# Neighbour coefficients shifted by partition DMAs, PSUM seeded by ScalarE, and spectral mixing with the weights as moving operand

**Profiler page.** How to read it: one execution, slowest core, us unless ns; L and a number is a source line. 1 busy time by engine, 2 the same in 40 slices (tenths; PEclk the granted TensorE clock), 3 DMA queues, 4 the chain that set the end, 5 groups by cost and what they waited for, 6 DMA issues and landing times. The chain is left out here.

```text
span 18333.0 us, 364741 instructions
## 1 busy us (share of the span) xinstructions
PE 17371.5 (95%) x123282; PEld 14584.1 (80%) x123282; DVE 15211.7 (83%) x19973; ACT 7425.5 (41%) x13775; POOL 6747.1 (37%) x3601
## 2 busy tenths in 40 slices
PE   6799999999999999999999999999999999977788
PEld 5688888888888888888888888888888886577766
DVE  7799999999999999999999999999999995100133
ACT  0344444444444444444444444444444442100143
POOL 0344444444444444444444444444444442000011
PEclk9899999999999999999999999999999998855688
DMA  9000000000000000000000000000000003533467
GB/s 294 33 32 32 32 32 32 32 32 32 32 32 32 32 32 32 32 32 32 32 32 32 32 32 32 32 32 32 32 32 32 32 32 114 194 110 110 145 243 272
DMA packets 894536, 1149.57 MB, mean 63 GB/s; under 512 B 38000, under 2 KB 762992, under 8 KB 894192
## 3 DMA queue, kind: packets, MB, share of 16 engines
q1 hardware_dynamic: 857648, 1015.01, 16.7%
q0 software_dynamic: 36864, 134.23, 1.8%
HBM read 880.66 MB, written 268.44 MB: 63 GB/s over the span
## 5 line engine op out<-in xcount | busy, mean ns | idle before, releaser
L493 POOL TENSOR_TENSOR prod_old<-prod_old,co_src 128x512 f32<-128x512 f32 x1537 | 2173.3, 1414 | 3597.7 <-DVE minus_dab L582 2303.2
L886 PE MATMUL cbank<-conv_w,convin 128*128 128x128 f32 x24720 | 3093.7, 275 | 0.0
L886 PEld LDWEIGHTS cbank<-conv_w,convin 128*128 128x128 f32 x24720 | 3003.5, 192 | 39.0 <-issue 1.0
L924 PE MATMUL sum_bank<-mats,prod_c 128*128 128x128 f32 x20504 | 2686.3, 274 | 119.1 <-DVE prod_c L579 119.1
L924 PE MATMUL sum_bank<-mats,prod_w 128*128 128x128 f32 x20504 | 2686.2, 274 | 17.4
L579 DVE TENSOR_TENSOR prod_c<-co_cross,h_bank 128x1020 f32<-128x1020 f32 (+1 forms) x4100 | 2626.0, 681 | 0.0
L804 ACT COPY h_turned<-sum_bank 128x512 f32<-128x512 f32 x2051 | 1200.8, 585 | 3351.1 <-PE sum_bank L924 3351.1
L924 PEld LDWEIGHTS sum_bank<-mats,prod_c 128*128 128x128 f32 x20504 | 2296.5, 141 | 240.0 <-DVE prod_c L579 240.0
L579 DVE TENSOR_TENSOR prod_w<-co_cross,h_bank 128x1024 f32<-128x1024 f32 x2050 | 2483.8, 1212 | 0.0
L924 PEld LDWEIGHTS sum_bank<-mats,prod_w 128*128 128x128 f32 x20504 | 2296.0, 141 | 138.0 <-DVE prod_w L579 137.9
L493 POOL TENSOR_TENSOR s<-x,norm_scale 128x1536 f32<-128x1536 f32 x258 | 889.9, 3449 | 2438.5 <-ACT f L737 1884.2
(11 more groups left out here) (160 smaller groups left out, 29708.3 us busy)
## 6 DMA issues: line engine op xcount, KB each, us to landing
x<-in_x SPq DMA_DIRECT2D x515, 512.0 KB, 4.0
stat_rows<-in_x SPq DMA_DIRECT2D x256, 512.0 KB, 4.9
x_scratch<-x_tile SPq DMA_DIRECT2D x256, 512.0 KB, 2.6
an_rows<-x_scratch SPq DMA_DIRECT2D x256, 512.0 KB, 4.7
wl<-in_L_conv_weights SPq DMA_DIRECT2D x16, 8192.0 KB, 54.6
sy_rows<-x_scratch SPq DMA_DIRECT2D x256, 512.0 KB, 6.1
y<-sy_out POOLq DMA_DIRECT2D x256, 512.0 KB, 6.9
x<-in_x SPq DMA_DIRECT2D x518, 128.0 KB, 3.7
```

What stands on the lines that cost most here:

```text
L493: nc.gpsimd.tensor_tensor(out, a, b, op).then_inc(done, 1)
L886: mm = nc.tensor.matmul(cbank[:, :, :, g4 * CB:(g4 + 1) * CB], convin[:, g, dx:dx + P], conv_w[:, g, dx], start=False, stop=(g4 == NB_ // ...
L924: mm = nc.tensor.matmul(bank[:, h, r], tile[:, r, h * HALF:(h + 1) * HALF], mat(through), is_transpose=True, start=(start and h == 0 and r ...
```

**Old kernel.**

| what | value |
| --- | --- |
| median of 3 runs | 18335.2 us (18333.4 to 18339.71) |
| the profiled execution's own time, and its span | 18334.8 us, 18333.0 us |
| PE busy over the span | 17371.5 us (95%) |
| DVE busy | 15211.7 us (83%) |
| ACT busy | 7425.5 us (41%) |
| POOL busy | 6747.1 us (37%) |
| one load of mixing weights, 8192 KB | 54.6 us from issue to landing (16 of them) |
| convolution matmuls of layer 0, 128 moving columns in f32 | 24720 records, 3093.7 us busy |

**Computes.**

```python
g  = relu(_bn(_dwconv(h, wg),  ...));  g1 = relu(_bn(_dwconv(h, wg1), ...))
gy, gx = _sobel(h)
Dx = 1 / (gy*gy/LAM2 + 1);  Dy = 1 / (gx*gx/LAM2 + 1)
ux = 0.5*(roll(g, 1, axis=2) - roll(g, -1, axis=2))
vy = 0.5*(roll(g1, 1, axis=3) - roll(g1, -1, axis=3))
Ax, Ay, Bx, By, E = g*DT, g1*DT, Dx*DT, Dy*DT, (ux + vy)*DT
D = 1 / (1 + 2*Bx + 2*By)
cm_x, cp_x, cm_y, cp_y = -Ax + 2*Bx, Ax + 2*Bx, -Ay + 2*By, Ay + 2*By
c0 = 1 - 2*Bx - 2*By
for _ in range(5):
    prev = h
    h = D*(c0*h0 - 2*E*h + cm_x*roll(h, 1, axis=2) + cp_x*roll(h, -1, axis=2)
           + cm_y*roll(h, 1, axis=3) + cp_y*roll(h, -1, axis=3))
    h = h + D*(2*DT)*fsrc
    h0 = prev
x = x + relu(_bn(h, ...))                                  # layer 0
x_spec    = einsum('lmt,bctm->bclm', pct*w, rfft(gn(x))*(2*pi/nlon))
out_block = einsum('bilm,iolm->bolm', x_spec, wc)          # the mixing: 32 x 32 modes, 128 x 128 channels
x = x + irfft(einsum('lmt,bclm->bctm', pct, out_spec))*nlon
```

**Patch.** Layer 0. (1) The coefficients for west and east go into one tile `co_cross` and are shifted by DMAs from SBUF to SBUF, of 112, 15 and 1 partitions each; the two permutation matmuls and ScalarE's two copies of their results are gone. (2) ScalarE writes the convolution's bias into `cbank` and one of the three parts of the self term into `kbank`; the matmuls that did it are gone. (3) ScalarE copies `f` into the state's bank, and step 1 reads that. (4) The residual is added by accumulating transposes of `x` onto `turn`, where ScalarE has put the output; VectorE's addition is gone and ScalarE copies the sum.

Mixing and synthesis. The 16 columns of `spec` (and a crossed copy) are the stationary operand, 128 columns of the weights move, two matmuls accumulate; each weight buffer is loaded again when it alone has been read. The result goes to DRAM, and the synthesis loads it with the mode `l` on the partitions; its picking copies and transposes are gone.

```diff
+                def shift(j, p):
+                    for i in range(2):
+                        sp.wait_ge(S["cross_done"], j * 2 + i + 1)
+                        for a, b in ((0, 112), (112, P - 1)):
+                            to, at = (slice(a, b), slice(a + 1, b + 1))[::1 if i == 0 else -1]
+                            sp.dma_start(co_cross[to, W_SLOT(p) + i], co_cross[at, i]).then_inc(shift_loaded[i], 16)
+                        to, at = (slice(P - 1, P), slice(0, 1))[::1 if i == 0 else -1]
+                        sp.dma_start(co_cross[to, W_SLOT(p) + i], co_cross[at, i]).then_inc(shift_loaded[i], 16)
...
                 def products(j, p, k):
...
                     if k == 1:
-                        h = f[p]
-                        dve.wait_ge(S["f_ready"], j + 1)
+                        dve.wait_ge(S["state_ready"], j + 1)
...
-                        dve.wait_ge(S["shifted_ready"], j * 2 + 2)
+                        for i in range(2):
+                            dve.wait_ge(shift_loaded[i], j * 48 + 48)
...
-                def last(j, p):
...
-                    tt(x1_tile[:, :, UR * p:UR * (p + 1)], out_turned[:], turn[:].rearrange("c (h r) w -> c h r w", h=2),
-                       ALU.add, S["x1_added"])
...
+                def state_copy(j, q):
...
+                    nc.scalar.copy(h_bank[q][:], f[q][:]).then_inc(S["state_ready"], 1)
+                def bias_seed(j, h):
...
+                    nc.scalar.copy(cbank[:], conv_bias[:, h]).then_inc(S["bias_set"], 1)
+                def self_seed(j, q):
...
+                    nc.scalar.copy(kbank[:], ab[:, 1, UR * q:UR * (q + 1), 0:NLON]).then_inc(S["self_seeded"], 1)
+                def x1_copy(j, p):
...
+                    nc.scalar.copy(x1_tile[:, :, UR * p:UR * (p + 1)], turn[:].rearrange("c (h r) w -> c h r w", h=2)).then_inc(S["x1_added"], 1)
...
-                def shifted(j, p, i):
-                    act.wait_ge(S["shift_done"], j * 2 + i + 1)
-                    nc.scalar.copy(co[p]["cross"][:, i, 0], kbank[:]).then_inc(S["shifted_ready"], 1)
...
-                        nc.tensor.matmul(cbank[:].rearrange("p k r c -> p (k r c)"), row_pick[:],
-                                         conv_bias[:, h].rearrange("p k r c -> p (k r c)"), start=True, stop=False, skip_group_check=True)
+                        pe.wait_ge(S["bias_set"], j * 2 + h + 1)
...
-                def shift_prev(j, p):
...
-                def shift_next(j, p):
...
                 def turn_x(j, p):
...
-                    pe.wait_ge(S["convin_ready"], j * 2 + 8)
+                    pe.wait_ge(out_ready[p], pair_of(j) * 2 + 2)
...
+                            sp.wait_ge(mixed, (t * 2 + i + 1) * (LL * 2))
+                            sp.dma_start(wl[i][:], w_rows[:, :, bass.ds((t * 2 + 2 + i) * LL, LL), :]).then_inc(w_loaded[i], 16)
...
-                                        mm = nc.tensor.matmul(obank[l][c][:, m].rearrange("p s b -> p (s b)"),
-                                                              wl[i][:, :, l, 2 * m + c], part, start=True, stop=True)
+                                            to = obank[l][c][32 * r:32 * r + SB, q, :]
+                                            nc.tensor.matmul(to, straight[l][:, m].rearrange("p s b -> p (s b)"), wl[i][:, :, l, 2 * m],
+                                                             start=(q == 0), stop=False, skip_group_check=True)
+                                            mm = nc.tensor.matmul(to, crossed[l][:, m].rearrange("p s b -> p (s b)"), wl[i][:, :, l, 2 * m + 1],
+                                                                  start=False, stop=True, skip_group_check=True)
...
+                            pool.dma_start(by_l[s][:, :, c, :], by_l_rows[s, :, :, c, :]).then_inc(by_l_loaded[s], 16)
```

More of the change, by code:

```diff
@@ L332, in _ @@
                         chain(ins)
[L334 to L345, removed]
+                    for h in range(2):
+                        for ro in range(2):
+                            ins = nc.vector.tensor_copy(conv_bias[:, h, :, ro, :], bn_bias[:, 0:2, h * HALF:(h + 1) * HALF])
+                    chain(ins)
                     for b in range(B + 1):
@@ L400, in build @@
             minus_dab = sb("minus_dab", pair_shape)
-            co = [{k: sb(f"co{i}_{k}", [P, 2] + pair_shape[1:] if k == "cross" else unit_shape) for k in
-                   ("cross", "self", "old", "src", "start")} for i in range(2)]
+            co = [{k: sb(f"co{i}_{k}", unit_shape) for k in ("self", "old", "src", "start")} for i in range(2)]
+            co_cross = sb("co_cross", [P, 10, UR, NLON])
             prod_w = [sb(f"prod_w{i}", pair_shape) for i in range(2)]
@@ L421, in build @@
                 relu_done pads_ab sobel_done squares_done v_ready pm_ready ln_done rcp0_ready coef_step
-                old_ready start_ready cross_done self_done shift_done shifted_ready f_ready f_scaled_ready
-                x_turned x1_added x1_stats x1_stored padded mask_ready""".split()
+                old_ready start_ready cross_done self_done f_ready f_scaled_ready
+                x_turned x1_added x1_stats x1_stored padded mask_ready
+                bias_set cbank_open self_seeded state_ready""".split()
             S = {k: sem(k) for k in names}
+            shift_loaded = [sem(f"shift_loaded{i}") for i in range(2)]
             products_done = [sem(f"products_done{i}") for i in range(2)]
@@ L473, in _ @@
                     sp.dma_start(x6[:, a, :], x_rows[:, r:r + a.stop - a.start, :]).then_inc(S["x6_loaded"], 16)
+                shift(0, 0)
+                shift(1, 1)
                 with sp.Fori(0, NG) as t:
@@ L483, in _ @@
                     load6(n, above, below)
+                    shift(t * 2 + 2, 0)
+                    shift(t * 2 + 3, 1)
                     sp.wait_ge(S["x1_added"], t * 2 + 2)
@@ L659, in products @@
                         tt(prod_self[p][:], c["self"][:], h[:], ALU.mult, done)
-                        dve.wait_ge(S["shifted_ready"], j * 2 + 2)
-                    tt(prod_w[p][:], c["cross"][:, :, 0], h[:].unsqueeze(1).broadcast_to(pair_shape), ALU.mult, done)
+                        for i in range(2):
+                            dve.wait_ge(shift_loaded[i], j * 48 + 48)
+                    tt(prod_w[p][:], co_cross[:, W_SLOT(p):W_SLOT(p) + 2], h[:].unsqueeze(1).broadcast_to(pair_shape), ALU.mult, done)
                     if k > 1:
@@ L831, in half @@
                     v_of(j + 2, p)
-                    shifted(j + 1, o, 0)
+                    if previous:
+                        x1_copy(j - 1, o)
+                    state_copy(j + 1, o)
+                    if p == 0:
+                        block_rows(j + 3, o)
                     evacuate(j, p, 3)
-                    shifted(j + 1, o, 1)
+                    if p == 0:
+                        f_copy(j + 3, o)
                     relu(j + 2, p, 1)
+                    bias_seed(j + 3, 0)
+                    square(j + 2, p, 1)
+                    if p == 1:
+                        block_rows(j + 3, o)
                     pads_ab(j + 2, p)
-                    square(j + 2, p, 1)
-                    block_rows(j + 3, o)
+                    self_seed(j + 2, p)
                 nc.scalar.preload_act_table_set("natural_log_exp_and_others")
@@ L853, in _ @@
                     if j == 0:
+                        state_copy(0, 0)
                         f_scale(0, 0)
@@ L895, in sobel, with self_term @@
                                      start=True, stop=True).then_inc(S["sobel_done"], 1)
-                def self_term(j, q, parts=range(3)):
+                def self_term(j, q, parts=range(3), seeded=True):
                     a, b = ab[:, 0, UR * q:UR * (q + 1)], ab[:, 1, UR * q:UR * (q + 1)]
@@ L1000, in half @@
                     sobel(j + 2, p, 1)
+                nc.tensor.matmul(cbank[:].rearrange("p k r c -> p (k r c)"), mat("eye"), conv_bias[:, 0].rearrange("p k r c -> p (k r c)"),
+                                 start=True, stop=True).then_inc(S["cbank_open"], 1)
                 for j in range(2):
@@ L1215, in _ @@
                             for l in range(LL):
-                                pe.wait_ge(mixed_out, (t * 2 + i) * (OUT_STEPS * LL))
-                                for m in range(MODES):
-                                    part = spec[:, bass.ds((t * 2 + i) * LL + l, 1), m, :, :].rearrange("p a s b -> p (a s b)")
-                                    for c in range(2):
-                                        mm = nc.tensor.matmul(obank[l][c][:, m].rearrange("p s b -> p (s b)"),
-                                                              wl[i][:, :, l, 2 * m + c], part, start=True, stop=True)
@@ L1222, in _ @@
-                                mm.then_inc(mixed, 1)
+                                n = (t * 2 + i) * LL + l
+                                pe.wait_ge(turned_in, n * 3 + 3)
+                                for c in range(2):
```

(94 more changed lines are left out.)

190 lines of the change are left out of this document (78 added, 112 removed).

**After the run.** The edit saved 7.3% of the run time.

The kernel with the change takes 16995.1 us (median of four runs, 16979.9 to 16997.3) against 18334.3 us: a ratio of 0.9268, with a 95% interval of 0.9252 to 0.9284. The profiled execution's span is 16991.8 us against 18333.0 us, 1341.2 us less.

| stage | before, us | after, us | less, us |
| --- | --- | --- | --- |
| up to the mixing's first matmul (layer 0 and analysis) | 16110.8 | 15348.9 | 761.9 |
| first to last matmul of the mixing | 1168.0 | 663.9 | 504.1 |
| behind it (mostly the synthesis) | 1054.2 | 979.0 | 75.2 |

A forecast was written before the change was run, and what follows sets the result against it. The prediction took TensorE to bound layer 0, with VectorE close behind and binding after the change. Savings of 930 us in layer 0, 600 in the mixing and 80 in the synthesis took 18335 to 16725 us, range 16400 to 17150.

The forecast's parts named there:

- the 24.6 us forecast: Layer 0: TensorE's busy time left in a half after shedding two shift matmuls, one self-term part and two bias matmuls.
- floor is 26.2 us: Layer 0: VectorE's least time a half, without the 0.68 us addition and tnewton's supposed 0.98 us of waiting.
- the 930 us forecast: Layer 0: total saving claimed, 1.8 us less in each of 514 halves, at 26.9 us a half.
- the 6 us allowed: Layer 0: time claimed for the shift DMAs to land, under VectorE's step 3 and the first products.
- 0.25 us in the forecast: Mixing: time claimed for each of 2048 matmuls at clock 1.00, taken from the convolutions; 512 us in all.
- The synthesis saves 80 us: Synthesis: losing its transposes, which went at the pace of 68.3 us of copies, was claimed to save 80 us.

**Why the time was forecast well, and which steps of the forecast failed.**

The forecast was 16725 us, in a range of 16400 to 17150 us; 16995.1 us was measured against 18334.3 us. The direction was right and each of the three stages gained, but the gain was put 270 us too high: two of the terms were too large, and two mechanisms named for layer 0 were wrong. The main cause of the gain is layer 0, 765 of the 1341 us between the profiled executions. Its round through the engines, once for each "half" (one pass of every engine's loop, one unit of two image rows), went from 28.70 to 27.21 us, because TensorE lost matmuls and because GpSimd no longer blocks one VectorE instruction for long in every second half: in the new kernel, two of the matmuls put back cost 377 us of layer 0, and the long block put back 455 us. The mixing gave 504 us and the synthesis 75 us.

*TensorE bounds layer 0 before, with VectorE close behind.* Right. With VectorE's statistics cut to 8 elements nothing moved (half 28.70 us); with one matmul of TensorE cut from 512 to 8 columns the half fell by 0.22 us, and then VectorE was busy 97.7%. So TensorE's relief alone had little to give; the next limit was at 28.48 us.

*TensorE sheds 3.8 of its 28.4 us a half: 1.03 us for each of three matmuls of 512 columns, 0.38 for each of two bias matmuls.* Too large. These are busy times, and each has a tail that overlaps its neighbour. From one start to the next the kernel before has 0.86 and 0.22 us (its timeline, TensorE alone):

```profile
8009.42 0.38 PE L881 MATMUL cbank<-conv_bias,row_pick 128*128 128x512 bf16 x1
8009.64 1.50 PE L886 MATMUL cbank<-conv_w,convin 128*128 128x128 f32 x12
8010.97 1.02 PE L913 MATMUL kbank<-co_cross,mats 128*128 128x512 f32 x2
8011.83 0.60 PE L924 MATMUL sum_bank<-mats,prod_old 128*128 128x128 f32 x4
```

By these the five matmuls are 3.0 us. TensorE's busy time fell by 2.4 us, from 28.4 to 26.0 us, and not to the 24.6 us forecast; the rest was not followed.

*tnewton, the VectorE instruction behind `pm` in the coefficients, spends 0.98 of its 1.67 us waiting behind ScalarE and TensorE, and this will go.* Its time went to 0.85 us, but this step failed in its mechanism. The trace has its input ready before it starts; it runs beside GpSimd's 3.45 us normalisation and ends 0.56 us after it. With ScalarE's copy of `f`, the unit's normalised input, alone put back to its old place, GpSimd again waited for it, tnewton again took 1.73 us, and the kernel took 17453.5 us, 458 us more. The forecast had no term for the edit that moves this copy, so that this time came out near its number was luck. The Trainium skill, "SBUF — State Buffer", section "SBUF: two separate sides", says that a VectorE instruction with two inputs in SBUF and a GpSimd instruction that reads SBUF lock each other out of a shared port pair, and that the one that starts second blocks until the first ends. The trace agrees: 2.77 us beside GpSimd, 0.68 us without it.

*The bound passes to VectorE, whose floor is 26.2 us; a half takes 26.9 us.* VectorE's busy time is 26.1 us, near the forecast, but in part because two errors cancel. tnewton gave 0.87 us and not 0.98. The first product of step 1, which read `f` in SBUF and now reads the state's bank, gave 0.24 us that the forecast didn't have: it took 1445 ns where the same product of the other steps, and every one of them after the change (1207 ns), took about 1.21 us (kernel before, by form, 5000 to 10000 us):

```profile
L579 DVE TENSOR_TENSOR prod_c<-co_cross,h_bank 128x1020 f32<-128x1020 f32 x697 | 842.4, 1209 | 0.0
...
L579 DVE TENSOR_TENSOR prod_c<-co_cross,f 128x1020 f32<-128x1020 f32 x175 | 252.8, 1445 | 0.0
```

And VectorE's work is not the bound, which cost 0.3 us a half. Cutting VectorE's statistics in the new kernel left the half at 27.22 us, and cutting a TensorE matmul left it at 27.21 us. What sets it is the round from VectorE's products of step 3 (the last that a half does for its own unit) over TensorE's sum, ScalarE's copy, the turn back, the last convolutions, the second Sobel matmul and ScalarE's square of it back to `pm`, the first coefficient instruction of VectorE, in front of which VectorE waits 0.77 us. With the Sobel matmul ahead of the turn back, and no work removed, the half is 26.77 us and the kernel takes 16774.3 us. So layer 0 gave 765 us and not the 930 us forecast.

*The DMAs that shift the coefficients by one partition land in time.* Right: 2.5 us from issue to landing against the 6 us allowed, and VectorE waits for them once, 21.3 us in the whole run. Shifting with the two permutation matmuls again, the new kernel took 17383.8 us, with layer 0 377 us longer. With the 455 us that layer 0 lost when the copy of `f` was put back, that is 832 us, more than the 765 us that it gained from all edits: these are not shares of a sum, but each the price of putting one edit back while the rest stays. What the other edits of layer 0 are worth (bias and self term written by ScalarE, `f` copied into the state's bank, the residual added by TensorE) was not measured one by one.

*The mixing saves 650 us if the clock rises to 1.00, 270 us if not (0.3), 600 us counted.* With the chances given, the two cases come to 0.7 x 650 + 0.3 x 270 = 536 us, not 600, so the sum was 64 us off before anything ran. The clock rose to 1.00, and the stage saved 504 us where that case had 650. The mis-sized term is the matmul, 0.25 us in the forecast and 0.324 us measured, 152 us over the 2048 matmuls: it was priced from convolutions that read neighbouring columns, and here the columns lie 512 bytes apart. Reading neighbouring weights instead took TensorE's busy time from 664 to 390 us, 0.19 us a matmul, though the stage then fell only to 592 us, waiting for its stores and loads. The Trainium skill, "SBUF — State Buffer", section "Door 1: The DMA port swizzle (why `[64,N]` ≈ `[32,N]`)", says that an access which crosses to a new 16-byte line pays a penalty; every column read here does, and the run agrees in direction. Of the 504 us, the reloading of each buffer on its own is 251 us (measured in the old kernel) or 269 us (taken out of the new one). The rest, 253 or 235 us, came with the turned operands and the clock, which no run tells apart.

*The synthesis saves 80 us.* 75.2 us. No experiment took this stage apart; the trace after shows one new wait, 18.3 us for the first load of the mixing's result, that the forecast had at nothing.

**What to carry to other kernels.**

When two engines are over 95% busy, cut each one's work a little before believing that either binds: here, after the change, 0.5 us less work of either moved nothing, and moving one matmul and its square forward in the order, with no work removed, was worth 221 us. When an instruction of one shape jumps between two lengths (0.68 and 2.77 us here), look at what GpSimd runs beside it, and at what makes GpSimd start then. Price a matmul from a row with the same step between its moving columns (0.324 against 0.19 us here), and take what its removal gives from the start of one to the start of the next, not from its busy time (0.86 against 1.02 us here).

**What the runs showed of the hardware.**

- A VectorE `scalar_tensor_tensor` of 128x512 with two SBUF inputs took 0.68 us alone and 2.77 us beside a GpSimd `tensor_tensor` of 3.45 us. The length of `s<-x` itself was the same in both traces (3.45 and 3.47 us).
- TensorE's granted clock stayed at 0.50, its level of 1.2 GHz, while it was busy 97% with 128x128 weight loads and 16 moving columns to each (387.55 of 400 us, in the old kernel with each weight buffer reloaded on its own). With the operands turned, 16 stationary columns and 128 moving ones, it rose within the stage's first 50 us to 1.00, the level of 2.4 GHz, and with the old waits for weights put back the mean was still 0.86 and 0.84 in the stage's two parts. The windows view of its matmuls alone (PE busy us (count), clock, DMA share, GB/s):

```profile
15325.00:15350.00 25.00, 1.10 (x6) 0.50 0.96 282
15350.00:15375.00 25.00, 25.00 (x155) 0.95 0.98 274
15375.00:15400.00 25.00, 25.00 (x157) 1.00 0.36 83
```

- An f32 matmul of 128 moving columns took 0.324 us when they lie 512 bytes apart, against 0.19 us for neighbouring ones, with the same 16-column stationary operand and at a lower mean clock (0.83 against 1.00).
